# Masking the rows of a state step on ScalarE instead of VectorE

**Profile.** One profiled execution on the slowest core, in us unless ns is written; L12 is line 12 of the kernel. 1 busy time (PEld: TensorE's weight loads), 2 busy tenths in 40 slices (PEclk: granted clock), 3 DMA queues, 4 the chain that ended last, 5 costly groups with the idle time before them and its releaser, 6 DMA issues. The chain is left out here.

```text
span 1739.8 us, 54082 instructions; the slowest of 8 cores (1730.7 to 1739.8 us)
## 1 busy us (share of the span) xinstructions
PE 1324.4 (76%) x22822; PEld 962.1 (55%) x22822; DVE 1272.0 (73%) x3086; ACT 884.0 (51%) x1822; POOL 690.0 (40%) x678
## 2 busy tenths in 40 slices
PE   4235788888888888888875468888878888888885
PEld 2124666666666666666643246665646566565564
DVE  5487787777777876663212489999889999999982
ACT  4334444444444554555212236666656666666663
POOL 0324555555555655554310033344343333333320
PEclk8555766666666876877555669999999999989997
DMA  2100000000000000000001200003021020020000
GB/s 48 54 1 2 3 3 3 3 3 3 3 2 3 3 4 3 3 4 3 4 2 64 91 10 26 26 26 102 25 86 29 26 89 26 26 89 26 25 26 19
DMA packets 23362, 43.16 MB, mean 25 GB/s; under 512 B 4849, under 2 KB 15537, under 8 KB 22354
## 3 DMA queue, kind: packets, MB, share of 16 engines
q1 hardware_dynamic: 23122, 39.71, 7.5%
HBM read 22.27 MB, written 0.26 MB: 13 GB/s over the span
## 5 line engine op out<-in xcount | busy, mean ns | idle before, releaser
L1700 PE MATMUL ps<-layer_wqkv,xs 128*128 128x512 f32 x392 | 194.4, 620 | 20.2 <-POOL xs L1659 10.6
L1290 DVE TENSOR_TENSOR_SCAN ps<-small_consts,ps 128x64 f32<-128x64 f32 x512 | 149.6, 292 | 21.9 <-DVE rc_resets L1238 0.5
L1311 DVE TENSOR_TENSOR rc_state<-rc_state_decayed,ps 128x256 f32<-128x256 f32 x128 | 53.3, 416 | 140.2 <-PE ps L759 89.1
L553 POOL TENSOR_TENSOR rc_state_decayed<-rc_state,rc_p 128x256 f32<-128x256 f32 x128 | 82.8, 647 | 160.4 <-DVE rc_state L1311 159.2
L1750 PE MATMUL ps<-kt,qt 128*64 128x64 f32 x2048 | 87.2, 249 | 55.4 <-ACT kt L1872 55.4
L1271 DVE TENSOR_TENSOR ps<-rc_thresholds,ps 128x60 f32<-128x60 f32 x512 | 112.3, 219 | 12.1 <-DVE ps L1290 0.5
L1684 POOL TENSOR_TENSOR pr<-pr,rs 128x1024 f32<-128x1024 f32 x32 | 60.9, 1902 | 150.7 <-DVE rs L2026 150.7
L1750 PEld LDWEIGHTS ps<-kt,qt 128*64 128x64 f32 x2048 | 78.9, 161 | 71.5 <-issue 71.5
L1657 POOL COPY xs<-xa 64x160 f32<-64x160 f32 x33 | 10.2, 309 | 261.5 <-PE ps L1700 195.2
L1700 PEld LDWEIGHTS ps<-layer_wqkv,xs 128*128 128x128 f32 x392 | 70.0, 196 | 77.2 <-issue 63.1
L742 PE MATMUL ps<-rc_ux,rc_kd_rows 32*64 32x128 f32 x1024 | 76.3, 377 | 45.0 <-ACT rc_ur L1033 26.2
(11 more groups left out here) (320 smaller groups left out, 3791.8 us busy)
## 6 DMA issues: line engine op xcount, KB each, us to landing
vs<-vs SPq DMA_DIRECT2D x33, 384.0 KB, 3.5
layer_wqkv<-in_wqkv SPq DMA_DIRECT2D x6, 1536.0 KB, 8.1
vs<-vs SPq DMA_DIRECT2D x32, 128.0 KB, 3.6
layer_wo_pairs<-in_wo SPq DMA_DIRECT2D x6, 512.0 KB, 8.0
layer_w<-in_w SPq DMA_DIRECT2D x6, 341.0 KB, 6.8
layer_w<-in_w SPq DMA_DIRECT2D x6, 192.0 KB, 6.0
x_stream<-in_x SPq DMA_DIRECT2D x4, 256.0 KB, 7.7
gate_wff<-in_L_attn_Wff SPq DMA_DIRECT2D x3, 256.0 KB, 3.5
```

Of the source, the lines that this page charges most:

```text
L553: return pool.tensor_tensor(out, x, y, ALU.mult)
L1290: dve.tensor_tensor_scan(links[:, to:to + SCAN], s.ratios, links[:, link(k):link(k) + SCAN], 0.0, ALU.mult, ALU.add).then_inc(q["resets"], 1)
L1700: ins = pe.matmul(ps[:, bank0 + m, :], xs[:, j % 2, HALO:HALO + TILE], wqkv[:, l % 2, col + 512 * m:col + 512 * m + 512], start=True, stop ...
```

**Starting point.**

| | before |
|---|---|
| time, median of 3 | 1744.34 us (1743.28 to 1744.69) |
| profiled execution | 1741.61 us, span of its slowest core 1739.8 us |
| PE / DVE / ACT / POOL busy | 1324.4 / 1272.0 / 884.0 / 690.0 us |
| 185 to 633 us (groups without outputs) | PE 366.57, DVE 347.32, ACT 214.44, POOL 246.89 us busy; granted clock 0.71 |
| 633 to 925 us (groups with outputs) | PE 244.49, DVE 139.04, ACT 122.83, POOL 124.24 us busy; granted clock 0.69 |

**Reference program.**

```python
def step(carry, ins):
    s, mem = carry
    qt, kt, vt, dt, at, bt = ins
    mem = DECAY * mem + dt
    hard = (mem > THR).astype(mem.dtype)
    spike = sg + stop_gradient(hard - sg)        # sg = sigmoid(SBETA * (mem - THR))
    mem = mem - spike * THR
    alpha = sigmoid(at + asp * spike)
    beta = sigmoid(bt[..., None] + sum(spike * bsp, -1, keepdims=True))
    ...
    s = s * alpha[..., None]
    pred = einsum('bhk,bhkv->bhv', kt, s)
    s = s + (beta * kt)[..., None] * (vt - pred)[:, :, None, :]
    out = einsum('bhk,bhkv->bhv', qt, s)
    return ((s, mem), out)
```

**Change tried.** ScalarE makes `ux` in slot 1 with two activations, one per head, each reading the same `U` and scaled by one column of the head mask; VectorE's one multiplication of both halves is gone. TensorE waits for two increments of `ux_ready` per step. ScalarE waits ahead of them for `u_mm`, and for `ds_mm` of the step before, which was the last reader of `ux`. The copy to `ur` no longer waits for `ux_ready`.

```diff
@@ pe, state, u % 4 == 2
-                        pe.wait_ge(q["ux_ready"], n + 1)
+                        pe.wait_ge(q["ux_ready"], 2 * n + 2)
@@ act, state
-                    if gives(g) and u % 4 == 2:
-                        act.wait_ge(q["ux_ready"], n + 1)
+                    if u % 4 == 1:
+
+                        act.wait_ge(q["u_mm"], n + 1)
+                        if n:
+                            act.wait_ge(q["ds_mm"], n)
+                        for j in range(2):
+                            act.activation(ux[:, j, :], U, ACT.Copy, scale=s.head_mask[:, j:j + 1]).then_inc(q["ux_ready"], 1)
+                    elif gives(g) and u % 4 == 2:
                         if opair:
                             act.wait_ge(q["o_mm"], opair)
                         act.activation(ur[:], U, ACT.Copy).then_inc(q["ur_ready"], 1)
@@ dve, state
-                mask = s.head_mask.unsqueeze(2).broadcast_to([P, 2, DK])
-                    if u % 4 == 1:
-
-                        dve.wait_ge(q["u_mm"], n + 1)
-                        dve.tensor_tensor(ux[:], U.unsqueeze(1).broadcast_to([P, 2, DK]), mask, ALU.mult)\
-                           .then_inc(q["ux_ready"], 1)
-                    elif u % 4 == 3:
+                    if u % 4 == 3:
```

**Estimate beforehand.** In the recurrence no one engine is full; the masking's place in each engine's queue was taken to count. Terms +12 +8 -10 gave +10 us; the forecast was 1753 us, 8 in 10 between 1731 and 1775.

**After the run.** Change in run time: +1.4%.

The changed kernel took 1769.38 us (median; 1765.18 us the fastest) against 1744.51 us before. The ratio is 1.0135, with a 95% interval of 1.0115 to 1.0155: slower by about 24 us. Some executions of every kernel here ran in a slower state, 2 to 3% longer at a lower granted clock on one die or both; the medians in us are over all executions, the ratios and intervals over the others alone, so where the two differ the ratio counts. The profiled execution took 1769.48 us.

The account below looks back on a forecast made before the run.

Parts of the forecast that it names:

- The late last step costs 2 us, VectorE regains 0.84 us of it: Last step of each group, masking behind ScalarE's key norm: about 1.2 us lost in each of ten groups without outputs, 12 us.
- At the third step (step 2) a delay of 0.3 us is absorbed by a wait of 4 us: Third step of a group: the masking's shorter delay, 0.3 us, costs nothing because a 4 us wait is already there.
- The added activations cost 8 us in the six groups with outputs: Groups with outputs: masking adds 0.35 us ahead of the ur copy in roughly half the steps, 24 x 0.35 = 8 us.
- The freed VectorE time gives perhaps 10 us back: Whole recurrence: freed VectorE time, and steps with ScalarE idle while VectorE is behind, return perhaps 10 us.
- Two activations follow each other in about 0.35 us: Masking on ScalarE: two activations like the 128x64 ur copy, 216 ns each, overlap to take about 0.35 us per step.
- VectorE's lateness sets most steps, 1725 us: Recurrence: TensorE slack catches up the late norm; 36 us less some ScalarE delays returns; faster by over 0.2% given 0.27.

**Why the prediction had the direction right and the size wrong.**

The forecast was 1753 us, 8.5 us slower, and the change cost about 24 us (1769.38 us against 1744.51 us). The time lies in the forecast range of 1731 to 1775 us, but the sum behind the middle of it was wrong. Steps are counted from 0 to 7 within a group of eight; groups 1 to 9 are those without outputs, the first left out, and their times are means over the eight cores.

**The main cause.** In the last of the eight steps of each group, ScalarE's fixed order has the four-pass key norm ahead of the masking. Before the change VectorE masked 0.07 us after `U` was complete; in the changed kernel ScalarE began 1.85 us after it, and the step grew from 3.65 to 5.27 us. With only this one masking of each group moved to ScalarE the kernel took 1772.85 us, the ratio of the whole change (1.0142 against 1.0135); with only this one given back to VectorE it took 1748.3 us against 1745.14 us. With all maskings on ScalarE but the norm issued just behind the last one, groups 1 to 9 of the recurrence took 402.07 us instead of 416.85 (401.06 before the change); that whole kernel took 1755.68 us, a ratio of 1.0039 (0.9999 to 1.0079). It is the place in the queue.

**"The late last step costs 2 us, VectorE regains 0.84 us of it": the first half held, the second failed.** The delay was read from rows of the kernel before. The update matmuls started 2.41 us after `U` instead of 0.53 us, 1.88 us later, and the step grew by 1.62 us. The regain of 0.28 us on each of the next three steps didn't come: steps 0, 1 and 2 changed by +0.03, -0.26 and +0.46 us, so that only step 1 gained it. In step 0 the masking did start sooner after `U` (0.41 us instead of 0.73 us), but `U` came 0.30 us later after the previous sum. The granted clock falls some 2.7 us (before) or 3.0 us (changed) after `U` of the last step (medians). Behind the late masking TensorE's next `U` matmuls come only after that fall: the clock over them was 0.57 instead of 0.96, and on core 3 they took 0.65 us, as at the lower of the two levels, instead of 0.43 us. With the last masking back on VectorE, or the norm issued behind it, the clock there was 0.94. With it back on VectorE step 0 still took only 0.07 us less than before, as the masking began 0.30 us sooner and took 0.24 us longer. So a group cost 1.76 us and not 1.2 us.

**"At the third step (step 2) a delay of 0.3 us is absorbed by a wait of 4 us": this failed.** In step 2 the masking stood behind the four activations that make `be` and began 1.57 us after `U` instead of 1.22 us, and took 0.54 us instead of 0.28 us. That step grew by 0.46 us, and step 3, which has the wait of 4 us, didn't make up for it: it grew too, by 0.19 us (and by 0.17 us where only the last masking had moved). In that wait TensorE idles for ScalarE's copy of `al` (nine waits, 25.1 us before and 23.7 us after the change, on core 3), which ends 8.0 us after ScalarE begins `be` in both kernels. So the wait ends with ScalarE's own queue and gave no slack for a delay in it; that a later `be` pushed `al` back is read from these rows and not tested.

**"The added activations cost 8 us in the six groups with outputs": near in size, not shown in its cause.** These groups took 5.8 us longer, and the nearness may be chance. How that splits isn't settled: their length on single cores ran from 284.67 us to 295.29 us before the change, with a granted clock of 0.72 on the first of these cores and 0.68 on the second, and with only the last step of each group moved, 6 maskings and not the 24 late ones of the forecast, they already took 295.06 us against 295.31 us with all 48.

**"The freed VectorE time gives perhaps 10 us back": this step failed most.** The other terms of the forecast, 12 and 8 us, make 20 us, close to what was measured; the credit of 10 us took the sum down by half. Nothing of it was left over. With seven of eight maskings on ScalarE and the last on VectorE, VectorE is freed of 112 multiplications, nearly 32 us, and the kernel wasn't faster than before (1.0017, 1.0003 to 1.0032): in groups 1 to 9, steps 1 and 5 became 0.29 and 0.19 us shorter, and steps 2 and 3 together 0.46 us longer. The changed kernel's profile shows where that time went: VectorE idled 219.2 us before the state sum, against 140.2 us before the change. The engine had been waiting for TensorE at that point in 69 of the 128 steps already (core 3), and an earlier arrival there only lengthens the wait. Where VectorE had masked late, as in step 5 (1.54 us after `U` before, 0.07 us after), ScalarE masked at once, but the update matmuls then waited 1.39 us instead of 0.26 us behind TensorE's own work, and the step gained 0.19 us. The credit also left out that the masking itself got longer on ScalarE (below).

**"Two activations follow each other in about 0.35 us": mis-sized.** It was taken from the `ur` copy, 216 ns, which has no operand for its scale. With the mask column as scale one activation took 313 ns and a pair 0.52 us. Replacing the pair by one unscaled activation of the same 128 elements a row, which takes 0.26 to 0.30 us and leaves the mask out, brought the ratio from 1.0135 to 1.0091, about 8 us back. The Trainium skill, page "ScalarE: Activation LUTs", section "What ACT_TABLE_LOAD costs", says that each per-partition pointer operand adds about 93 ns to an activation and that activations in a row overlap by about as much; the trace agrees, with 313 - 216 = 97 ns for the one and 2 x 313 - 520 = 106 ns for the other.

**The way to the other side, "VectorE's lateness sets most steps, 1725 us": it didn't come.** VectorE had masked 0.7 to 2.4 us after `U` in five of the eight steps, but taking the masking from it shortened only steps 1 and 5 by more than 0.1 us. The Trainium skill, page "Perfetto Trace Analysis", section "Optimizing Scalar/DVE Operations", says that moving some work from VectorE to ScalarE may make sense if VectorE is saturated. Here it wasn't: in 185 to 633 us, the groups without outputs, it was busy for 347.32 of 448 us, and 66.8 us of its idle time stood right before the two instructions of the state loop (51.0 us before the state sum, 15.8 us before the masking).

**What to carry to other kernels.**

When an instruction of a recurrence moves to another engine, look at what stands ahead of it in that engine's fixed order at every place of the loop, and not at the engine's busy share: here one masking in eight, behind 2.5 us of unrelated work, cost as much as the whole change, and moving that work one slot took away 14.8 of the 15.8 us that nine groups had lost. Count the delay of the late place in full, and look at what it pushes the next work into: here TensorE's next matmuls slipped behind a fall of its clock. Count time freed on an engine as nothing where that engine already waits for another at its next step of the loop, and a wait as slack only after asking which engine ends it.

**What was not expected of the hardware.**

The delay of the last step moved the next `U` matmuls behind a fall of the granted clock that stands at nearly the same place in both kernels: 0.65 us instead of 0.43 us for the same 16 matmuls. Why the clock falls there stays open. Over groups 1 to 9 the mean granted clock was 0.67 in the changed kernel and 0.71 before it. It came back with the place in the queue alone: 0.72 with the norm issued behind the masking.

A per-partition scale made a 128x64 activation take 313 ns instead of 216 ns, so that two of them (0.52 us) cost about twice the one VectorE multiplication of 128x128 (0.28 us) or the one unscaled activation of 128x128 (0.26 to 0.30 us). In the same program the eight cores needed between 284.67 and 295.29 us for the same six groups; that spread is larger than the effect sought in that stage.
